# A fifth slot for two of sixteen loaded blocks in an adjacency network, laid where two high halves come later

## The chip, the cores and the metric

The kernel runs on one core of a Trainium2 chip. The metric is the device time of one execution in microseconds, lower is better. The engines are PE (matmuls), DVE, ACT and POOL (elementwise work), and SP, which here only issues transfers and waits.

## The reference, cut to what matters

`x` is 2048x256, `adj` a sparse symmetric-pattern matrix of 2048x2048 in float32. Six graph layers, then one normed layer:

```python
h = maximum(layernorm(x), 0)
for W in (W1, ..., W6):           # widths 128, 128, 64, 128, 128, 256
    h = relu(adj @ (h @ W))
x = x + h
h = maximum(layernorm(x), 0)
adj_hat = adj + eye; d = adj_hat.sum(1) ** -0.5
x = x + relu((d[:, None] * adj_hat * d[None, :]) @ h @ W7)
```

## The kernel before, in words

The matrix stays in SBUF for the whole kernel as two float16 halves, `at_hi` and `at_lo`, each 128 partitions x 16 blocks x 2048. The first stage, the first 80 us or so, loads the transposed matrix in 16 blocks of 128 rows (1 MB, float32, block c), and does four things with each block while its float32 form is there:

- `column_sums(c)` on ACT (L392): absolute values in bfloat16 with their sum per partition. They are written into a free piece of `at_lo`, or for blocks 12 and 13 into `z_hi` and `z_lo`.
- `column_scale(c)` on POOL (five tiny steps, L342 to L346; on DVE from block 12 on, L606 to L609): a power of two for the block, `ascale`.
- `high_halves(c)` on ACT (L399) and then `low_halves(c)` on DVE (L623): the two float16 halves.
- `columns(c)` on PE (L1053): layer 1's product with the float32 block, four of 512 columns, which the trace shows as eight matmuls. For blocks 12 to 15 it is `last_columns`, part by part.

The float32 form lies in `ring`, which has CG = 4 slots; block c takes slot c % 4. SP issues the load of block c >= 4 only when `columns(c - 4)` and `low_halves(c - 4)` have ended (semaphores `l1_mm` and `a_lo`). SP's queue also holds, behind block 12's load, the writing out of the turned scales (`tab_rows_out`), and behind block 13's their reading back to all partitions (`tab_rows_in`), before blocks 14 and 15.

Each engine's order is written out by hand. On PE the products of a block stand between the small work of layer 1's input: `transposes(p)` turns the normed rows of piece p (piece 4 is blocks 8 to 11, piece 5 blocks 12 to 15), DVE's `hT_taken(p)` (L615, for p of 4 and 5) copies them out of PSUM, and `first_z(p)` (L1047) multiplies them by W1. The copy `hT` has no buffer of its own: it is the last 512 float16 columns of each block of `at_hi`. `row_sums` (L1071) adds the absolute values of four blocks (two at the end), `tab_rows(g)` (L1081) turns four blocks' scales, which ACT's `tab_copy` (L405) takes out. ACT's queue has `tab_copy(0)` and `tab_copy(1)` right behind `high_halves(8)`.

At the end of the stage DVE's queue is `low_halves(12)`, `column_scale(14)`, `low_halves(13)`, `evacuate(1, 0)` (L649: `zT` <- `acc` times `tabrow`); PE's `small_a(1, 0)` (L1143) waits for that `zT`, and behind it stands the rest of PE's queue. `zT` (128 x 512 float32) is first written by `evacuate(1, 0)`. From there on all layers are PE's products with short work of the other engines between.

Of the kernel before, what the change touches and what calls it, by code (L numbers as in the profile page):

```python
# [23 lines left out]
P = 128  # L24
F32 = mybir.dt.float32
# [4 lines left out]
ACT = mybir.ActivationFunctionType  # L30
# [19 lines left out]
def adjacency_net(nc, x, adj, adj_t, w1, small, w6, w7, out):  # L50
    N, D = out.shape
    NC = N // P
    H = w1.shape[1] // 2
    Q = small.shape[1] - 3 * P
    IT = 512
    G = N // IT
    CG = IT // P
# [5 lines left out]
    with ExitStack() as ctx:  # L63
        def sb(name, shape, dt):
            return ctx.enter_context(nc.sbuf_tensor(name, shape, dt))

        def sem(name):
            return ctx.enter_context(nc.semaphore(name))

        at_hi = sb("at_hi", [P, NC, N], F16)  # L70
        at_lo = sb("at_lo", [P, NC, N], F16)
        ring = sb("ring", [P, CG, N], F32)
# [6 lines left out]
        zT = sb("zT", [P, IT], F32)  # L79
# [20 lines left out]
        ascale = sb("ascale", [P, NC], F32)  # L100
# [32 lines left out]
        W1 = wts[:, 0:2 * P].rearrange("p (h n) -> p h n", h=2)  # L133
# [11 lines left out]
        hT = at_hi[:, :, N - IT:N].bitcast(F32)  # L145
# [21 lines left out]

        plus_eye = zT[:, :].rearrange("p (c n) -> p c n", c=CG)

        def abs_of(c):  # L170
            if c in (NC - 4, NC - 3):
                return abs_h[c % 2]
            return at_lo[:, c + CG if c < NC - CG else 2 * NC - 3 - c, :].bitcast(BF16)

        def z1_of(c):
            return z1_h[c // (NC // 2)][:, c % (NC // 2), :]
# [3 lines left out]
        work01 = work[:, 0:2, :].rearrange("p b n -> p (b n)")  # L180
# [3 lines left out]

        pieces = ((0, 1), (1, 2), (2, 4), (4, 8), (8, 12), (12, 16))
        x_in = [sem(f"x_in{p}") for p in range(len(pieces) - 1)]
        row_in = [sem(f"row_in{s}") for s in range(CG)]
        w_first = sem("w_first")
        w_in = sem("w_in")
        w_late = sem("w_late")  # L190
# [11 lines left out]
        hT_mm = sem("hT_mm")  # L202
        hT_done = sem("hT_done")
        z1_mm = sem("z1_mm")
        z1_ready = sem("z1_ready")
        l1_mm = sem("l1_mm")
# [13 lines left out]
        a_lo = sem("a_lo")  # L220
# [31 lines left out]
        @block.sync  # L252
        def _(sp):
            def load_x(p):
                a, b = X_PIECES[p]
                sp.dma_start(xs[:, a:b, :].rearrange("p c f -> p (c f)"),
                             x[a * P * D:b * P * D].rearrange("(p n) -> p n", p=P)).then_inc(x_in[p], 16)

            def load_columns(c):
                sp.dma_start(ring[:, c % CG, :], adj_t[c * P:(c + 1) * P, :]).then_inc(row_in[c % CG], 16)  # L260

            load_x(0)
            sp.dma_start(wts[:, 0:2 * P], w1).then_inc(w_first, 16)
            load_columns(0)
            load_x(1)
            load_columns(1)
            load_x(2)
            load_columns(2)
            sp.dma_start(wts[:, 2 * P:5 * P + Q], small).then_inc(w_in, 16)
            load_columns(3)  # L270
            load_x(3)
            load_x(4)
            sp.dma_start(w6s[:, :], w6).then_inc(w_late, 16)
            def tab_rows_out(g):

                sp.wait_ge(tab_cast, g + 1)
                sp.dma_start(tab_rows_dram[g * CG:(g + 1) * CG, :],
                             tab_turned[:, g // 2, g % 2 * P:g % 2 * P + P]).then_inc(tab_out[g], 16)

            def tab_rows_in(g):  # L280

                sp.wait_ge(tab_out[g], 16)
                sp.dma_start(tabrow[:, g * IT:(g + 1) * IT],
                             tab_rows_dram[g * CG:(g + 1) * CG, :].rearrange("c p -> (c p)").unsqueeze(0).to_broadcast(
                                 [P, IT])).then_inc(tab_in[g], 16)

            for c in range(CG, NC):
                sp.wait_ge(l1_mm, c - CG + 1)
                sp.wait_ge(a_lo, c - CG + 1)
                load_columns(c)  # L290
                if c == 12:
                    tab_rows_out(0)
                    tab_rows_out(1)
                if c == 13:
                    tab_rows_in(0)
                    tab_rows_in(1)
            for g in range(2, G):
                tab_rows_out(g)
                tab_rows_in(g)
            sp.dma_start(w7s[:, :, :].rearrange("p h n -> p (h n)"), w7).then_inc(w_late, 16)  # L300
            sp.wait_ge(acc_done, G)
            sp.wait_ge(a_lo, NC)
            for b in range(NC):
                if b >= 2:
                    sp.wait_ge(deg_row, b - 1)
                sp.dma_start(again[b % 2], adj[b * P:(b + 1) * P, :]).then_inc(again_in[b % 2], 16)
            stores = [CG * g for g in range(G)] + [NC - 2, NC - 1, NC]
            for c, d in zip(stores, stores[1:]):
                sp.wait_ge(o_done, d)
                sp.dma_start(out_v[:, c:d, :], xs[:, c:d, :]).then_inc(stored, 16)  # L310
            sp.wait_ge(stored, 16 * (len(stores) - 1))
# [67 lines left out]
        def _(act):  # L379
# [6 lines left out]

            def column_sums(c):

                act.wait_ge(row_in[c % CG], 16 * (c // CG) + 16)
                if c >= NC - 2:  # L390
                    act.wait_ge(r_mm, 3)
                nc.scalar.activation(abs_of(c), ring[:, c % CG, :], ACT.Abs,  # L392
                                     accum_out=rowsum[:, c:c + 1]).then_inc(abs_done, 1)

            def high_halves(c):

                act.wait_ge(a_scale, c + 1)
                act.wait_ge(z1_mm, [k for k, (a, b) in enumerate(pieces) if a <= c < b][0] + 1)
                nc.scalar.activation(at_hi[:, c, :], ring[:, c % CG, :], ACT.Copy,  # L399
                                     scale=ascale[:, c:c + 1]).then_inc(a_hi, 1)  # L400

            def tab_copy(g):
# [5 lines left out]
            hT_copy(0)  # L408
            hT_copy(1)
            column_sums(0)  # L410
            for c in range(NC - 1):
                column_sums(c + 1)
# [11 lines left out]
                if c == NC - 3:  # L424
                    tab_copy(2)
            high_halves(NC - 1)

            def z_bank(l, it, width):
# [111 lines left out]
        def _(dve):  # L540
# [70 lines left out]
            def hT_taken(p):  # L611

                a, b = pieces[p]
                dve.wait_ge(hT_mm, p + 1)
                nc.vector.tensor_copy(hT[:, a:b, :], work01[:, 0:(b - a) * D].rearrange(  # L615
                    "p (c f) -> p c f", c=b - a)).then_inc(hT_done, 1)

            def low_halves(c):

                dve.wait_ge(a_hi, c + 1)  # L620
                if c >= CG:
                    dve.wait_ge(r_mm, c // CG if c < NC - 2 else 5)
                nc.vector.scalar_tensor_tensor(out=at_lo[:, c, :], in0=ring[:, c % CG, :], scalar=ascale[:, c:c + 1],  # L623
                                               in1=at_hi[:, c, :], op0=ALU.mult, op1=ALU.subtract).then_inc(a_lo, 1)

            def last_tab_copy():
# [389 lines left out]
        def _(pe):  # L1016
# [20 lines left out]
            def first_z(p):  # L1037

                a, b = pieces[p]
                pe.wait_ge(hT_done, p + 1)  # L1040
                if p == 0:
                    pe.wait_ge(w_first, 16)
                else:
                    pe.wait_ge(z1_ready, p)
                for c in range(a, b):
                    for h in range(2):
                        last = nc.tensor.matmul(work[:, 3, (c - a) * P:(c - a + 1) * P],  # L1047
                                                hT[:, c, h * P:(h + 1) * P], W1[:, h, :], start=h == 0, stop=h == 1)
                last.then_inc(z1_mm, 1)

            def first_product(c, it):

                return nc.tensor.matmul(acc[:, it * IT:(it + 1) * IT], z1_of(c),  # L1053
                                        ring[:, c % CG, it * IT:(it + 1) * IT], start=c == 0, stop=c == NC - 1)

            def columns(c):

                pe.wait_ge(row_in[c % CG], 16 * (c // CG) + 16)
                for k, (a, b) in enumerate(pieces):
                    if a == c:  # L1060
                        pe.wait_ge(z1_ready, k + 1)
                for it in range(G):
                    last = first_product(c, it)
                last.then_inc(l1_mm, 1)
# [175 lines left out]
            def last_columns(its, cs):  # L1240

                for c in cs:
                    pe.wait_ge(row_in[c % CG], 16 * (c // CG) + 16)
                for it in its:
                    for c in cs:
                        done = first_product(c, it)
                    if cs[-1] == NC - 1:
                        done.then_inc(acc_done, 1)
# [125 lines left out]
```

## Time and profile before

| | us |
|---|---|
| median of 3 runs | 368.58 (368.31 to 369.06) |
| the profiled execution | 367.59 |
| its span | 365.6 |
| PE busy in the span | 359.1 |
| DVE / ACT / POOL busy | 171.9 / 144.9 / 40.8 |
| granted clock of TensorE | 1.00, so 2.4 GHz, throughout |

The profiled execution has 2.0 us outside its span. Busy times are of one execution; a row of the timeline gives the start, the duration, the engine, the line and what was written from what, and in brackets how long the engine had stood idle and what ended that.

### The profile page before, as it was taken

The page shows a single profiled execution, that of the slowest core. Times are in us where ns is not written, and L with a number is a line of the kernel's source. Part 1 is how long each engine was busy: PE and PEld are TensorE (multiplying, and loading weights), DVE is VectorE, ACT ScalarE, POOL GpSimd, SP SyncE. Part 2 cuts the span into 40 slices and gives each one's busy share as a digit, 9 for nine tenths or more (in the row PEclk, how much of TensorE's full clock was granted, in tenths as well). Part 3 has the DMA queues.
Part 4 walks back from the last instruction along what each step waited for, and adds up shares of the span by engine and source line. Part 5 has one row for each costly group of instructions (what it writes and reads, how often), then busy time and mean ns, then how long its engine had stood idle before and what let it go on. Part 6 is the DMA issues. An engine that isn't in the chain of part 4 may idle for free.

```text
span 365.6 us, 4920 instructions
## 1 busy us (share of the span) xinstructions
PE 359.1 (98%) x1856; PEld 178.5 (49%) x1856; DVE 171.9 (47%) x388; ACT 144.9 (40%) x172; POOL 40.8 (11%) x90
## 2 busy tenths in 40 slices
PE   7999999999999999999999999999999999999995
PEld 6554545355444444444544444544554555545552
DVE  3688788699522154454360531156756510500102
ACT  3799898961334565545610000123142120200101
POOL 2435644000000000000003001011101000000000
PEclk9999999999999999999999999999999999999999
DMA  8967757624166546436000000000000010010101
GB/s 301 418 238 248 276 194 249 231 59 149 82 229 231 221 173 230 183 116 228 2 0 0 0 0 3 0 0 2 1 0 2 0 57 2 0 57 2 57 2 57
DMA packets 8675, 39.30 MB, mean 107 GB/s; under 512 B 848, under 2 KB 3792, under 8 KB 4560
## 3 DMA queue, kind: packets, MB, share of 16 engines
q1 hardware_dynamic: 8656, 39.03, 29.3%
q8 instruction: 13, 0.21, 0.2%
q14 instruction: 6, 0.05, 0.0%
HBM read 36.93 MB, written 2.10 MB: 107 GB/s over the span
## 4 chain that ended last, share of the span: by engine, by line
PE 91%; ACT 3%; DMA 2%; issue 2%; DVE 2%; POOL 0%; POOLq 0%; DVEq 0%; ACTq 0%; SPq 0%
PE acc L1100 19%; PE acc L1101 19%; PE acc L1102 19%; PE acc L1053 10%; PE acc L1126 8%; PE acc L1131 4%; DMA ring<-in_adj_t 2%; PE work L1047 2%; ACT at_hi L399 1%; ACT at_lo L392 1%; PE acc L1143 1%; PE work L1020 1%; PE work L1151 1%; PE work L1152 1%; PE work L1150 1%
## 5 line engine op out<-in xcount | busy, mean ns | idle before, releaser
L1100 PE MATMUL acc<-at_lo,z_hi 128*128 128x512 f16 (+1 forms) x256 | 97.0, 379 | 0.0
L1101 PE MATMUL acc<-at_hi,z_lo 128*128 128x512 f16 (+1 forms) x256 | 97.0, 379 | 0.0
L1102 PE MATMUL acc<-at_hi,z_hi 128*128 128x512 f16 (+1 forms) x256 | 97.0, 379 | 0.0
L623 DVE SCALAR_TENSOR_TENSOR at_lo<-ring,ascale,at_hi 128x2048 f16<-128x2048 f32 x16 | 37.6, 2347 | 7.6 <-ACT at_hi L399 7.5
L1102 PEld LDWEIGHTS acc<-at_hi,z_hi 128*128 128x128 f16 x256 | 25.1, 98 | 30.2
L1100 PEld LDWEIGHTS acc<-at_lo,z_hi 128*128 128x128 f16 x256 | 25.1, 98 | 28.3 <-issue 0.4
L1101 PEld LDWEIGHTS acc<-at_hi,z_lo 128*128 128x128 f16 x256 | 25.1, 98 | 28.0
L399 ACT ACTIVATE at_hi<-ring,ascale 128x2048 f16<-128x2048 f32 x16 | 31.8, 1990 | 0.6 <-POOL ascale L346 0.6
L1126 PE MATMUL acc<-at_hi,z_hi 128*128 128x512 f16 x128 | 31.2, 380 | 0.0
L447 ACT ACTIVATE ring<-ring 128x2048 f32<-128x2048 f32 x16 | 30.4, 1901 | 0.0
L1053 PE MATMUL acc<-ring,z_lo 128*128 128x512 f32 x64 | 29.3, 597 | 0.0
L1053 PE MATMUL acc<-ring,z_hi 128*128 128x512 f32 x64 | 29.1, 600 | 0.2 <-DVE z_hi L597 0.2
L392 ACT ACTIVATE at_lo<-ring 128x2048 bf16<-128x2048 f32 x14 | 26.6, 1901 | 3.3 <-DMA ring<-in_adj_t 3.3
L990 DVE SCALAR_TENSOR_TENSOR ring<-acc,sc,ring 128x512 f16<-128x512 f32 x7 | 5.3, 751 | 45.1 <-ACT ring L520 45.1
L1100 PE MATMUL acc<-at_lo,ring 128*128 128x512 f16 x64 | 24.3, 379 | 0.0
L1101 PE MATMUL acc<-at_hi,ring 128*128 128x512 f16 x64 | 24.3, 379 | 0.0
L1102 PE MATMUL acc<-at_hi,ring 128*128 128x512 f16 x64 | 24.3, 379 | 0.0
L520 ACT ACTIVATE ring<-acc,sc 128x512 f16<-128x512 f32 x7 | 4.8, 687 | 48.8 <-PE acc L1102 48.8
L649 DVE SCALAR_TENSOR_TENSOR zT<-acc,tabrow 128x512 f32<-128x512 f32 x12 | 8.3, 688 | 31.9 <-PE acc L1102 31.3
L1126 PEld LDWEIGHTS acc<-at_hi,z_hi 128*128 128x128 f16 x128 | 11.3, 98 | 15.5 <-issue 4.3
L1053 PEld LDWEIGHTS acc<-ring,z_hi 128*128 128x128 f32 x64 | 11.6, 190 | 13.2 <-issue 13.0
L1053 PEld LDWEIGHTS acc<-ring,z_lo 128*128 128x128 f32 x64 | 11.4, 190 | 12.7 <-issue 11.8
(227 smaller groups left out, 411.7 us busy)
## 6 DMA issues: line engine op xcount, KB each, us to landing
ring<-in_adj_t SPq DMA_DIRECT2D x16, 1024.0 KB, 4.9
ring<-in_adj SPq DMA_DIRECT2D x16, 1024.0 KB, 4.8
xs<-in_x SPq DMA_DIRECT2D x3, 512.0 KB, 13.2
out<-xs SPq DMA_DIRECT2D x3, 512.0 KB, 2.9
xs<-in_x SPq DMA_DIRECT2D x2, 256.0 KB, 4.6
tabrow<-tab_rows SPq DMA_DIRECT2D x4, 128.0 KB, 4.8
w7s<-in_w SPq DMA_DIRECT2D x1, 256.0 KB, 3.7
out<-xs SPq DMA_DIRECT2D x1, 256.0 KB, 2.2
```

The source lines that it names most:

```text
L392: nc.scalar.activation(abs_of(c), ring[:, c % CG, :], ACT.Abs, accum_out=rowsum[:, c:c + 1]).then_inc(abs_done, 1)
L399: nc.scalar.activation(at_hi[:, c, :], ring[:, c % CG, :], ACT.Copy, scale=ascale[:, c:c + 1]).then_inc(a_hi, 1)
L447: nc.scalar.activation(again[b % 2], again[b % 2], ACT.Copy, accum_out=degree[:, b:b + 1]).then_inc(deg_row, 1)
L623: nc.vector.scalar_tensor_tensor(out=at_lo[:, c, :], in0=ring[:, c % CG, :], scalar=ascale[:, c:c + 1], in1=at_hi[:, c, :], op0=ALU.mult, ...
L649: ins = nc.vector.scalar_tensor_tensor(out=d, in0=src, scalar=0.0, in1=t, op0=ALU.max, op1=ALU.mult)
L1047: last = nc.tensor.matmul(work[:, 3, (c - a) * P:(c - a + 1) * P], hT[:, c, h * P:(h + 1) * P], W1[:, h, :], start=h == 0, stop=h == 1)
L1053: return nc.tensor.matmul(acc[:, it * IT:(it + 1) * IT], z1_of(c), ring[:, c % CG, it * IT:(it + 1) * IT], start=c == 0, stop=c == NC - 1)
L1100: nc.tensor.matmul(out_, zh, b, start=first, stop=False)
L1101: nc.tensor.matmul(out_, zl, a, start=False, stop=False)
L1102: return nc.tensor.matmul(out_, zh, a, start=False, stop=last)
L1126: nc.tensor.matmul(out_, z_hi[:, (l - 1) % 2, j, :], at_hi[:, j, i], start=j == 0, stop=False)
L1131: done = nc.tensor.matmul(out_[half, :], z_hi[:, (l - 1) % 2, j, 0:Q], at_lo[:, j, i], start=False, stop=j >= NC - 2)
```

## The change: what it does

Blocks 4 and 9 go to a fifth slot, `spare_slot`, which is the memory of `at_hi` for blocks 14 and 15 read as 2048 float32: those two high halves are written last. The slots by block are now 0 1 2 3 4 0 1 2 3 4 0 1 2 3 0 1, so block 4 waits for no slot, blocks 5 to 9 for the block five before, blocks 10 to 13 also for the block five before, and blocks 14 and 15 for the block four before, as they did.

Since `hT` of blocks 14 and 15 lay in that memory, `hT_taken(5)` writes these two into `zT` instead, in a copy of its own, and `first_z(5)` reads them there. Three waits are added on ACT: `column_sums` of blocks 12 and 13 wait for the sixth group of transposes (`hT_mm` >= 6), and `high_halves(14)` waits for block 9's reader on PE and on DVE (`l1_mm`, `a_lo` >= 10).

```diff
+        SLOT = (0, 1, 2, 3, 4, 0, 1, 2, 3, 4, 0, 1, 2, 3, 0, 1)
+        spare_slot = at_hi[:, NC - 2:NC, :].rearrange("p c n -> p (c n)").bitcast(F32)
+
+        def raw(c):
+            return spare_slot if SLOT[c] == CG else ring[:, SLOT[c], :]
+
+        def landed(c):
+            return row_in[SLOT[c]], 16 * SLOT[:c + 1].count(SLOT[c])
+
+        def slot_before(c):
+            return max((k for k in range(c) if SLOT[k] == SLOT[c]), default=None)
+
+        def hT_of(c):
+            return zT[:, (c - NC + 2) * D:(c - NC + 3) * D] if c >= NC - 2 else hT[:, c, :]
...
-        row_in = [sem(f"row_in{s}") for s in range(CG)]
+        row_in = [sem(f"row_in{s}") for s in range(CG + 1)]
...
-                sp.dma_start(ring[:, c % CG, :], adj_t[c * P:(c + 1) * P, :]).then_inc(row_in[c % CG], 16)
+                sp.dma_start(raw(c), adj_t[c * P:(c + 1) * P, :]).then_inc(landed(c)[0], 16)
...
-                sp.wait_ge(l1_mm, c - CG + 1)
-                sp.wait_ge(a_lo, c - CG + 1)
+                if slot_before(c) is not None:
+                    sp.wait_ge(l1_mm, slot_before(c) + 1)
+                    sp.wait_ge(a_lo, slot_before(c) + 1)
...
-                act.wait_ge(row_in[c % CG], 16 * (c // CG) + 16)
+                act.wait_ge(*landed(c))
+                if c in (NC - 4, NC - 3):
+                    act.wait_ge(hT_mm, 6)
...
                 act.wait_ge(a_scale, c + 1)
+                if c == NC - 2:
+                    act.wait_ge(l1_mm, 10)
+                    act.wait_ge(a_lo, 10)
...
-                nc.vector.tensor_copy(hT[:, a:b, :], work01[:, 0:(b - a) * D].rearrange(
-                    "p (c f) -> p c f", c=b - a)).then_inc(hT_done, 1)
+                turned = work01[:, 0:(b - a) * D]
+                if p == 5:
+                    nc.vector.tensor_copy(zT[:, :], turned[:, 2 * D:4 * D])
+                    b, turned = NC - 2, turned[:, 0:2 * D]
+                nc.vector.tensor_copy(hT[:, a:b, :], turned.rearrange("p (c f) -> p c f", c=b - a)).then_inc(hT_done, 1)
...
-                                                hT[:, c, h * P:(h + 1) * P], W1[:, h, :], start=h == 0, stop=h == 1)
+                                                hT_of(c)[:, h * P:(h + 1) * P], W1[:, h, :], start=h == 0, stop=h == 1)
```

The other lines of the diff put `raw(c)` in the place of `ring[:, c % CG, :]` and `landed(c)` in the place of the old semaphore and count, on ACT, DVE and PE.

SP's queue from the last of the early loads to block 14 and 15, before (`ring<-in_adj_t` is a block's load, `tab_rows` and `tabrow` the turned scales):

```order
L273 DMA w6s<-in_w 128x256
L260 DMA ring<-in_adj_t 128x2048 [waits a_lo,l1_mm] x9
L277 DMA tab_rows<-w7s 4x128 [waits tab_cast] x2
L260 DMA ring<-in_adj_t 128x2048 [waits a_lo,l1_mm]
L283 DMA tabrow<-tab_rows 128x512 [waits tab_out0]
L283 DMA tabrow<-tab_rows 128x512 [waits tab_out1]
L260 DMA ring<-in_adj_t 128x2048 [waits a_lo,l1_mm] x2
```

and now:

```order
L288 DMA w6s<-in_w 128x256
L275 DMA at_hi<-in_adj_t 128x2048
L275 DMA ring<-in_adj_t 128x2048 [waits a_lo,l1_mm] x4
L275 DMA at_hi<-in_adj_t 128x2048 [waits a_lo,l1_mm]
L275 DMA ring<-in_adj_t 128x2048 [waits a_lo,l1_mm] x3
L292 DMA tab_rows<-w7s 4x128 [waits tab_cast] x2
L275 DMA ring<-in_adj_t 128x2048 [waits a_lo,l1_mm]
L298 DMA tabrow<-tab_rows 128x512 [waits tab_out0]
L298 DMA tabrow<-tab_rows 128x512 [waits tab_out1]
L275 DMA ring<-in_adj_t 128x2048 [waits a_lo,l1_mm] x2
```

The order of the transfers is the same; block 4's load has lost its wait, and the counts in the waits of blocks 5 to 13 are one block lower.

DVE's queue from `low_halves(8)` to `column_scale(12)`, before:

```order
L623 SCALAR_TENSOR_TENSOR at_lo<-ring,ascale,at_hi 128x2048 [waits r_mm,a_hi]
L615 COPY at_hi<-work 128x4x256 [waits hT_mm]
L623 SCALAR_TENSOR_TENSOR at_lo<-ring,ascale,at_hi 128x2048 [waits r_mm,a_hi] x2
L597 TENSOR_SCALAR z_lo<-work,rstd 128x128 [waits z1_mm,ln_pow]
L597 TENSOR_SCALAR z_lo<-work,rstd 128x128 x3
L606 TENSOR_SCALAR colz<-rowsum 128x1 [waits a_scale,abs_done]
```

and now:

```order
L647 SCALAR_TENSOR_TENSOR at_lo<-ring,ascale,at_hi 128x2048 [waits r_mm,a_hi]
L638 COPY zT<-work 128x512 [waits hT_mm]
L640 COPY at_hi<-work 128x2x256
L647 SCALAR_TENSOR_TENSOR at_lo<-at_hi,ascale 128x2048 [waits r_mm,a_hi]
L647 SCALAR_TENSOR_TENSOR at_lo<-ring,ascale,at_hi 128x2048 [waits r_mm,a_hi]
L618 TENSOR_SCALAR z_lo<-work,rstd 128x128 [waits z1_mm,ln_pow]
L618 TENSOR_SCALAR z_lo<-work,rstd 128x128 x3
L627 TENSOR_SCALAR colz<-rowsum 128x1 [waits a_scale,abs_done]
```

One copy of 1024 columns has become two of 512, and `low_halves(9)` behind them reads block 9 from the fifth slot.

## Rows read from the trace of the kernel before

**Rows 1.** The page, busy time of each engine with its share of the span.

```profile
PE 359.1 (98%) x1856; PEld 178.5 (49%) x1856; DVE 171.9 (47%) x388; ACT 144.9 (40%) x172; POOL 40.8 (11%) x90
```

**Rows 2.** Busy time by stretch: PE, PEld, DVE, ACT, POOL, granted clock, DMA share, GB/s.

```profile
60.00:64.00 4.00, 4.00 (x25) 1.40 (x23) 2.76 (x9) 3.39 (x4) 0.79 (x3) 1.00 0.82 286
64.00:68.00 4.00, 4.00 (x17) 1.49 (x16) 2.95 (x5) 3.13 (x4) 0.00 (x0) 1.00 1.02 379
...
72.00:76.00 4.00, 3.77 (x23) 1.88 (x22) 3.68 (x8) 4.00 (x4) 0.19 (x1) 1.00 0.24 33
```

**Rows 3.** Timeline of ACT: start, duration, what, and the idle time before it.

```profile
41.70 1.91 ACT L392 ACTIVATE at_lo<-ring 128x2048 bf16<-128x2048 f32 x1 [1.07 <-DMA ring<-in_adj_t]
...
43.62 1.99 ACT L399 ACTIVATE at_hi<-ring,ascale 128x2048 f16<-128x2048 f32 x1
...
49.99 0.42 ACT L405 ACTIVATE w7s<-work 4x128 bf16<-4x128 f32 x2 [0.60 <-PE work L1081]
...
58.37 1.91 ACT L392 ACTIVATE z_hi<-ring 128x2048 bf16<-128x2048 f32 x1 [0.39 <-DMA ring<-in_adj_t]
...
60.98 2.00 ACT L399 ACTIVATE at_hi<-ring,ascale 128x2048 f16<-128x2048 f32 x1 [0.61 <-POOL ascale L346]
...
67.64 1.91 ACT L392 ACTIVATE at_lo<-ring 128x2048 bf16<-128x2048 f32 x1 [0.87 <-DMA ring<-in_adj_t]
```

**Rows 4.** Timeline of PE's matmuls.

```profile
49.68 0.38 PE L1081 MATMUL work<-eye,ainv 128*4 128x128 f32 x2
...
73.72 0.61 PE L1071 MATMUL work<-at_lo,onesb 128*32 128x512 bf16 x8
74.57 1.16 PE L1143 MATMUL acc<-wts,zT 128*128 128x128 f32 x8 [0.23 <-DVE zT L649]
```

**Rows 5.** The chain that ended last: start, time in it, what.

```profile
45.23 0.98 PE work L1071 x16
...
60.44 7.17 DMA ring<-in_adj_t
```

**Rows 6.** Timeline of PE's weight loads, at block 14's last product and block 15's first.

```profile
69.08 0.19 PEld L1053 LDWEIGHTS acc<-ring,z_lo 128*128 128x128 f32 x1 [0.24 <-issue]
70.09 0.30 PEld L1053 LDWEIGHTS acc<-ring,z_lo 128*128 128x128 f32 x2 [0.82 <-DMA ring<-in_adj_t]
```

**Rows 7.** Timeline of DVE.

```profile
18.05 2.35 DVE L623 SCALAR_TENSOR_TENSOR at_lo<-ring,ascale,at_hi 128x2048 f16<-128x2048 f32 x1
...
54.41 1.22 DVE L615 COPY at_hi<-work 128x1024 f32<-128x1024 f32 x1 [1.19 <-PE work L1033]
55.55 2.34 DVE L623 SCALAR_TENSOR_TENSOR at_lo<-ring,ascale,at_hi 128x2048 f16<-128x2048 f32 x1
...
58.02 2.35 DVE L623 SCALAR_TENSOR_TENSOR at_lo<-ring,ascale,at_hi 128x2048 f16<-128x2048 f32 x1
...
63.02 2.35 DVE L623 SCALAR_TENSOR_TENSOR at_lo<-ring,ascale,at_hi 128x2048 f16<-128x2048 f32 x1 [1.17 <-ACT at_hi L399]
...
71.57 2.35 DVE L623 SCALAR_TENSOR_TENSOR at_lo<-ring,ascale,at_hi 128x2048 f16<-128x2048 f32 x1 [1.35 <-ACT at_hi L399]
73.84 0.68 DVE L649 SCALAR_TENSOR_TENSOR zT<-acc,tabrow 128x512 f32<-128x512 f32 x1
```

**Rows 8.** Timeline of POOL.

```profile
18.14 2.31 POOL L344 TENSOR_TENSOR colz<-colk,colz 128x1 f32<-128x1 f32 x1
...
43.15 0.19 POOL L346 TENSOR_TENSOR ascale<-mirror,ainv 128x1 int32<-128x1 int32 x1
...
58.00 0.19 POOL L343 TENSOR_SCALAR colk<-rowsum 128x1 f32<-128x1 f32 x1
58.27 2.14 POOL L344 TENSOR_TENSOR colz<-colk,colz 128x1 f32<-128x1 f32 x1
...
60.76 0.19 POOL L346 TENSOR_TENSOR ascale<-mirror,ainv 128x1 int32<-128x1 int32 x1
```

**Rows 9.** Timeline of SP's queue, the issue of block 15's load.

```profile
65.44 0.33 SPq L260 DMA_DIRECT2D ring<-in_adj_t  x1
```

More of the change, by code:

```diff
@@ L387, in column_sums @@
             def column_sums(c):
-                act.wait_ge(row_in[c % CG], 16 * (c // CG) + 16)
+                act.wait_ge(*landed(c))
+                if c in (NC - 4, NC - 3):
+                    act.wait_ge(hT_mm, 6)
                 if c >= NC - 2:
                     act.wait_ge(r_mm, 3)
-                nc.scalar.activation(abs_of(c), ring[:, c % CG, :], ACT.Abs,
+                nc.scalar.activation(abs_of(c), raw(c), ACT.Abs,
                                      accum_out=rowsum[:, c:c + 1]).then_inc(abs_done, 1)
@@ L397, in high_halves @@
                 act.wait_ge(a_scale, c + 1)
+                if c == NC - 2:
+                    act.wait_ge(l1_mm, 10)
+                    act.wait_ge(a_lo, 10)
                 act.wait_ge(z1_mm, [k for k, (a, b) in enumerate(pieces) if a <= c < b][0] + 1)
-                nc.scalar.activation(at_hi[:, c, :], ring[:, c % CG, :], ACT.Copy,
+                nc.scalar.activation(at_hi[:, c, :], raw(c), ACT.Copy,
                                      scale=ascale[:, c:c + 1]).then_inc(a_hi, 1)
@@ L622, in low_halves @@
                     dve.wait_ge(r_mm, c // CG if c < NC - 2 else 5)
-                nc.vector.scalar_tensor_tensor(out=at_lo[:, c, :], in0=ring[:, c % CG, :], scalar=ascale[:, c:c + 1],
+                nc.vector.scalar_tensor_tensor(out=at_lo[:, c, :], in0=raw(c), scalar=ascale[:, c:c + 1],
                                                in1=at_hi[:, c, :], op0=ALU.mult, op1=ALU.subtract).then_inc(a_lo, 1)
@@ L1053, in first_product @@
                 return nc.tensor.matmul(acc[:, it * IT:(it + 1) * IT], z1_of(c),
-                                        ring[:, c % CG, it * IT:(it + 1) * IT], start=c == 0, stop=c == NC - 1)
+                                        raw(c)[:, it * IT:(it + 1) * IT], start=c == 0, stop=c == NC - 1)
             def columns(c):
-                pe.wait_ge(row_in[c % CG], 16 * (c // CG) + 16)
+                pe.wait_ge(*landed(c))
                 for k, (a, b) in enumerate(pieces):
@@ L1242, in last_columns @@
                 for c in cs:
-                    pe.wait_ge(row_in[c % CG], 16 * (c // CG) + 16)
+                    pe.wait_ge(*landed(c))
                 for it in its:
```

## The prediction

> **What bounds the kernel now.** I read the page's busy times first, then the busy time by stretch, then each engine's timeline over the first 80 us, where the change acts. PE is busy for 359.1 of 365.6 us [rows 1]. In the loading stage it is just as full: 4.00 of 4 us in the stretches in which ACT has gaps, at a granted clock of 1.00 (2.4 GHz); only the stretch from 72 to 76 shows 3.77 [rows 2]. So the stage is not paced by the loads or by ACT, although ACT has most of the visible waits for loads: 1.07 us at block 8, 0.39 at block 12, 0.87 at block 14 [rows 3]. A load that comes sooner is worth what PE waits less.
>
> PE itself loses time at two places late in the stage. One is block 15's first product. The weight load before it starts at 69.08, one such step of PE takes 0.43 (the 0.19 of the row and the 0.24 before it), so the step behind would have followed at 69.51 and its matmul at 69.94. The row shows 70.09, with two loads in a row, the second of which takes another 0.11 before the regular steps go on: 70.20 against 69.94, a loss of **0.26** [rows 6]. The other is `small_a(1, 0)`. Sixteen matmuls of `row_sums` take 0.98 in the chain, so the eight that start at 73.72 last 0.49 and PE could go on at 74.21; it goes on at 74.57, when `zT` is there. A loss of **0.36** [rows 4, 5]. A later loss of PE that the bracketed waits show depends on what PE itself did just before, and moves with it.
>
> **The gain at blocks 8 and 12 is taken by other waits.** Block 8's load now waits for block 3 and not 4, and is there long before ACT wants it: ACT gets to `column_sums(8)` at 41.70 - 1.07 = 40.63. The next thing, `high_halves(7)`, needs POOL's scale, which ends at 43.15 + 0.19 = 43.34 [rows 8]; it began at 43.62 [rows 3], so 1.07 shrinks to about 0.25. What is left goes at `tab_copy(0)`: it waited 0.60 for PE's turned scales, which follow `columns(8)` at 49.68 [rows 3, 4], and will now wait 0.85. From 49.99 on ACT is where it was. At block 12 ACT starts at 57.98 and not 58.37, but `high_halves(11)` behind it waited 0.61 for POOL's scale, ended at 60.95 [rows 3, 8], and that depends on `column_sums(11)`, which lies behind `tab_copy`. It waits 1.0 then. The new wait of `column_sums(12)` for the transposes costs nothing: these ended before DVE's copy began at 54.41 [rows 7]. Behind that wait stands all of ACT's queue, which is why it would matter. `high_halves(14)` waits for readers of block 9 that ended at about 57.9 [rows 7], over 15 us before; it is 0, or a few hundredths for the further semaphores on an engine that PE does not wait for then.
>
> **Block 14: the gain that stays.** Its load was issued at 60.44 and took 7.17 [rows 5], against 70.09 - 65.44 = 4.65 for block 15's [rows 6, 9], since block 13's load, which waited for block 9's low halves (55.55 + 2.34 = 57.89), and the two reads of `tabrow` were issued right before. Block 13 now waits for block 8, whose low halves ended when DVE went idle at 54.41 - 1.19 = 53.22 [rows 7]: they go 4.7 us sooner. Block 14's load keeps its condition, block 10's low halves, 58.02 + 2.35 = 60.37 [rows 7]. With a free queue it lands at 60.44 + 4.65 = 65.1, before ACT wants it at 67.64 - 0.87 = 66.77 [rows 3]. The 0.87 goes, `high_halves(13)` ends 0.87 sooner, DVE's `low_halves(13)` starts at 70.70 and not 71.57, and `evacuate(1, 0)` at 72.97 and not 73.84 [rows 7]. `zT` is there at 73.65, before 74.21. **PE gets back 0.36.** What is late next is PE itself.
>
> **Block 15: unchanged, or later.** Its load waits for `low_halves(11)` as before, 63.02 + 2.35 = 65.37 [rows 7], so it is issued at 65.44 and lands at 70.09. That chain is `high_halves(11)` at 60.98, held by POOL's scale of block 11. The 0.26 stays as long as that scale is where it was.
>
> **The split copy.** A copy of 512 columns out of PSUM has its nearest row in `evacuate`, 0.68 [rows 7]. Neighbours on DVE overlap by 54.41 + 1.22 - 55.55 = 0.08, so the two take 2 x 0.60 = 1.20 where one took 1.14: +0.06, and `low_halves(9)` starts at 55.61 and ends at 57.95. From below: no less than 1.14. From above: 2 x 0.68 = 1.36, +0.22. PE's `first_z(5)` waits for this copy, but stands behind `columns(10)`, eight steps of 0.43 after transposes that end before 54.41: about 57.8, 2 us behind the copies' end. `low_halves(10)` waits for ACT until 57.98 anyway and stays at 58.02. What the 0.06 touches is POOL. Its scale of block 11 has to get its steps in between `low_halves` 9 and 10: a step began at 58.00, the next, at 58.27, took 2.14 in place of 0.19, until `low_halves(10)` was over [rows 7, 8]. Now `low_halves(9)` ends 0.06 later, so the step of 58.00 begins at 58.06, 0.04 after `low_halves(10)`. That it passes has a near row: it passed 0.02 before such a start. That it does not has one too: at 18.14, 0.09 behind the start at 18.05, a step took 2.31 [rows 7, 8]. I take that it passes, since 0.04 is nearer by a little.
>
> **Other parts.** The new first load of block 4 stands behind all early ones in SP's queue and waits for nothing that they wait for: 0. The low halves, absolute values and products that read the fifth slot have the same shapes: 0. If they were slower, ACT and DVE have slack, and PE would show it at once in its 0.43 a step. Sum: -0.36. The profiled execution goes from 367.59 to **367.2**, and the median of the runs, 0.99 above it, from 368.58 to **368.2**.
>
> **Rivals.**
> *POOL's step is caught.* Then the scale of block 11 ends not at 60.95 but 0.27 later (one more step, 58.00 to 58.27, comes behind `low_halves(10)`) [rows 8]. `high_halves(11)`, `low_halves(11)` and block 15's load are 0.27 later, PE comes to `small_a(1, 0)` at 74.48 in place of 74.57: -0.09, 368.5. The Trainium skill, page "SBUF — State Buffer", section "Who interferes with whom", says that a DVE instruction with two SBUF inputs and a GpSimd one that reads SBUF contend, and that whichever issues first holds the shared ports for all of its instruction. By that rule a step at 58.06 is caught; the row at 18.14 agrees, and the step 0.02 ahead of its DVE neighbour passed as it says.
> *Both of PE's waits go.* If block 15's load also came 0.26 sooner (a shorter landing with an empty queue): -0.62, 368.0. Against it: its landing was already the short one.
> *Slower: the POOL chain slips further.* If the first of the five steps does not get in between either, the scale is 0.54 later, block 15 too, and PE comes to `small_a(1, 0)` at 74.75: +0.18, 368.8. This decides the sign from a slip of 0.36 on. If POOL were kept out through DVE's next group as well, to about 61.4, the slip is some 1.5 and the time +1.2, 369.8. For it: the two `low_halves` now lie back to back. Against: POOL's steps have so far always got in between.
> *ACT paces the stage after all.* Then its waits for loads go, 1.07 + 0.39 + 0.87 = 2.3: 366.3. Against it stands that PE is full and ACT also waits for PE.
> *The change does not do what it says.* The reads of `tabrow` or the landing of block 14 stay where they were, and nothing moves: 368.6.
>
> **How the numbers follow.** Forecast 0.45; step caught 0.27; both waits 0.07; slower 0.07 at 368.8 and 0.02 at 369.8; ACT 0.03; nothing 0.09. The runs before lie from 0.27 below to 0.48 above their median. The range reaches from the case of both waits, 368.0 less 0.27, to 368.8 with half of that upper scatter: 367.7 to 369.1. It leaves out ACT, the far slower case and some scatter. A difference of 0.2% is 0.74 us, about what a measurement of this kernel can tell from no change. All likely cases lie within it: faster by more, 0.08 (ACT, and scatter on the better cases); slower by more, 0.05; within, 0.87.
>
> **What would show it.** In the trace of the changed kernel: ACT's waits for loads at blocks 8, 12 and 14 gone; the wait of `tab_copy(0)` for PE at 0.85 and `high_halves(11)` still behind POOL's scale at about 60.98; PE's wait for block 15 there (0.26, or 0.53 with the step caught); no wait of PE for `zT`; `evacuate(1, 0)` at about 73. I am wrong if PE has a new wait before 69 us, if a product from the fifth slot is longer than one from the ring, or if block 14 lands after 66.8.

## Result, and the profile after

| | before | changed kernel |
|---|---|---|
| median of 21 runs each | 369.65 us (368.31 to 372.91) | 367.99 us (367.03 to 370.11) |
| ratio | | 0.9951, 95% interval 0.9936 to 0.9966 |
| profiled execution, its span | 367.59, 365.6 | 367.11, 365.3 |

The changed kernel is faster: the ratio is 0.49% below 1, and 1.66 us lie between the medians. The time of 367.99 lies in the forecast range and on the forecast side, but the gain is over four times the 0.36 that the sum gave, and the whole interval lies beyond the 0.2% (0.74 us) that I had called about what can be told from no change. The traces alone differ by only 0.3 us in their spans. Both facts have to be explained.

The page of the changed kernel, and its busy time by stretch (PE, PEld, DVE, ACT, POOL, granted clock, DMA share, GB/s), against [rows 1, 2]:

```profile
span 365.3 us, 4923 instructions
...
PE 358.2 (98%) x1856; PEld 177.5 (49%) x1856; DVE 172.0 (47%) x389; ACT 144.7 (40%) x172; POOL 41.5 (11%) x90
```

```profile
64.00:68.00 4.00, 4.00 (x18) 1.56 (x17) 2.95 (x5) 4.00 (x4) 0.00 (x0) 1.00 0.43 127
68.00:72.00 4.00, 3.55 (x9) 1.32 (x8) 2.94 (x5) 4.00 (x5) 0.90 (x1) 1.00 0.36 150
72.00:76.00 4.00, 4.00 (x24) 2.08 (x23) 2.93 (x9) 4.00 (x4) 0.38 (x1) 1.00 0.18 33
```

PE's gap between 72 and 76 has gone (3.77 before, 4.00 now), and a larger one stands between 68 and 72 (3.55), where the trace of before had this:

```profile
68.00:72.00 4.00, 4.00 (x14) 1.64 (x11) 2.06 (x5) 4.00 (x5) 0.38 (x1) 1.00 0.35 147
```

ACT's timeline, against [rows 3]:

```profile
42.93 2.00 ACT L420 ACTIVATE at_hi<-ring,ascale 128x2048 f16<-128x2048 f32 x1 [0.85 <-POOL ascale L362]
...
49.55 0.42 ACT L426 ACTIVATE w7s<-work 4x128 bf16<-4x128 f32 x2 [0.83 <-PE work L1105]
...
57.45 1.89 ACT L410 ACTIVATE z_hi<-ring 128x2048 bf16<-128x2048 f32 x1
...
60.83 2.00 ACT L420 ACTIVATE at_hi<-ring,ascale 128x2048 f16<-128x2048 f32 x1 [1.39 <-POOL ascale L362]
...
66.52 1.89 ACT L410 ACTIVATE at_lo<-ring 128x2048 bf16<-128x2048 f32 x1
```

The three waits for loads (1.07, 0.39, 0.87) are gone, and in their place stand waits for POOL and PE: 0.85 at `high_halves(7)`, 0.83 at `tab_copy(0)`, 1.39 at `high_halves(11)`. Block 14 starts at 66.52 without a wait.

DVE's timeline and POOL's, against [rows 7, 8]:

```profile
57.58 2.35 DVE L647 SCALAR_TENSOR_TENSOR at_lo<-ring,ascale,at_hi 128x2048 f16<-128x2048 f32 x1
...
70.43 2.35 DVE L647 SCALAR_TENSOR_TENSOR at_lo<-ring,ascale,at_hi 128x2048 f16<-128x2048 f32 x1 [0.99 <-ACT at_hi L420]
72.70 0.68 DVE L673 SCALAR_TENSOR_TENSOR zT<-acc,tabrow 128x512 f32<-128x512 f32 x1
```

```profile
57.63 2.35 POOL L359 TENSOR_SCALAR colk<-rowsum 128x1 f32<-128x1 f32 x1
...
60.60 0.19 POOL L362 TENSOR_TENSOR ascale<-mirror,ainv 128x1 int32<-128x1 int32 x1
```

POOL's step at 57.63 began 0.05 behind the second low half and was held for 2.35: the rival on POOL happened. PE's weight loads and matmuls, against [rows 4, 6]:

```profile
68.64 0.19 PEld L1077 LDWEIGHTS acc<-ring,z_lo 128*128 128x128 f32 x1 [0.24 <-issue]
70.11 0.30 PEld L1077 LDWEIGHTS acc<-ring,z_lo 128*128 128x128 f32 x2 [1.28 <-DMA ring<-in_adj_t]
```

```profile
73.74 0.61 PE L1095 MATMUL work<-at_lo,onesb 128*32 128x512 bf16 x8
74.28 1.16 PE L1167 MATMUL acc<-wts,zT 128*128 128x128 f32 x8
```

`small_a(1, 0)` no longer waits for `zT`: it follows `row_sums` by 74.28 - 73.74 = 0.54, with no wait named, where it was 74.57 - 73.72 = 0.85. At block 15 the step after 68.64 was due at 69.50 and counts from 70.22: 0.72 lost, where it was 0.26.

**Two spans, one stage.** From the start of `columns(0)` to that of `small_a(1, 0)` the trace of before has 74.57 - 8.10 = 66.47, that of the changed kernel 74.28 - 7.66 = 66.62. In this pair the stage is 0.15 longer: PE lost 0.46 more at block 15 (0.72 against 0.26) and 0.85 - 0.54 = 0.31 less at `zT`. The span is shorter only since PE started block 0 0.44 sooner, and both traces issue the same transfers ahead of block 0. So the gain of the medians had to be looked for in other executions.

### The profile page after: what moved, and what is told of

It is laid out like the page before. It is cut to its first block, busy times and chain, and to the rows that moved or that the text cites. A ratio compares the mean times of both kernels' runs of the same rounds, so it can differ in the third digit from the quotient of the medians.

```text
span 365.3 us, 4923 instructions
## 1 busy us (share of the span) xinstructions
PE 358.2 (98%) x1856; PEld 177.5 (49%) x1856; DVE 172.0 (47%) x389; ACT 144.7 (40%) x172; POOL 41.5 (11%) x90
## 4 chain that ended last, share of the span: by engine, by line
PE 91%; DMA 3%; ACT 2%; DVE 1%; POOL 1%; issue 1%; SPq 0%; ACTq 0%; DVEq 0%
PE acc L1124 19%; PE acc L1125 19%; PE acc L1126 19%; PE acc L1077 11%; PE acc L1150 8%; PE acc L1155 4%; DMA ring<-in_adj_t 3%; PE work L1071 1%; ACT at_hi L420 1%; PE acc L1167 1%; PE work L1175 1%; PE work L1176 1%; PE work L1174 1%; PE work L1095 1%; ACT at_lo L410 1%
## 5 line engine op out<-in xcount | busy, mean ns | idle before, releaser
L647 DVE SCALAR_TENSOR_TENSOR at_lo<-ring,ascale,at_hi 128x2048 f16<-128x2048 f32 x14 | 32.9, 2348 | 7.2 <-ACT at_hi L420 7.1
L420 ACT ACTIVATE at_hi<-ring,ascale 128x2048 f16<-128x2048 f32 x14 | 27.8, 1990 | 2.2 <-POOL ascale L362 2.2
L1077 PE MATMUL acc<-ring,z_lo 128*128 128x512 f32 x56 | 25.7, 598 | 0.4 <-DMA ring<-in_adj_t 0.4
L1077 PE MATMUL acc<-ring,z_hi 128*128 128x512 f32 x56 | 25.5, 599 | 0.6 <-DMA ring<-in_adj_t 0.4
L410 ACT ACTIVATE at_lo<-ring 128x2048 bf16<-128x2048 f32 x12 | 22.8, 1898 | 1.6 <-DMA ring<-in_adj_t 1.6
L461 ACT ACTIVATE z_hi<-work,mm 128x512 f32 x4 | 2.7, 687 | 36.9 <-PE work L1209 36.9
L1155 PE MATMUL acc<-at_lo,z_hi 128*64 128x512 f16 x128 | 16.5, 384 | 0.0
```

The source lines that it names most:

```text
L410: nc.scalar.activation(abs_of(c), raw(c), ACT.Abs, accum_out=rowsum[:, c:c + 1]).then_inc(abs_done, 1)
L420: nc.scalar.activation(at_hi[:, c, :], raw(c), ACT.Copy, scale=ascale[:, c:c + 1]).then_inc(a_hi, 1)
L647: nc.vector.scalar_tensor_tensor(out=at_lo[:, c, :], in0=raw(c), scalar=ascale[:, c:c + 1], in1=at_hi[:, c, :], op0=ALU.mult, op1=ALU.subt ...
L1155: done = nc.tensor.matmul(out_[half, :], z_hi[:, (l - 1) % 2, j, 0:Q], at_lo[:, j, i], start=False, stop=j >= NC - 2)
```

## The experiments

Each trace below is split in three: the start of `columns(0)`; the stage from there to `small_a(1, 0)`; and the rest of the span. A ratio is to the kernel before, run beside the version, with the 95% interval in brackets. Theory A: the landing of the loads varies from execution to execution, four slots let that reach PE, and five don't. Theory B: the difference is elsewhere.

**1. The kernel before, unchanged, three traces in all.** No edit.

> The kernel before once more, without an edit, to see how it varies. Theory A (the loads' landing varies from run to run, and with four slots the lateness of blocks 8, 12 and 14 reaches PE while with five it does not): same median as before, ratio 1.000, with a spread of some us; its trace, if from a slower execution, shows ACT's waits for loads longer than 1.07, 0.39 and 0.87, and a longer wait of PE for block 15 or for zT, by about as much as the span is above 365.6. Theory B (the 1.66 us come from elsewhere, after the loading stage): the longer span shows after 84 us.

Measured: 369.89 us, ratio 0.9999 (0.9969 to 1.0028), span of the trace 367.2.

> The kernel before a third time, for one more trace of it: theory A: from the start of columns(0) to small_a(1, 0) it takes 66.5 us and more (66.5 and 67.3 in the first two traces, 66.6 in the changed kernel's, 65.8 where no row was late), with the difference in ACT's waits for blocks 12 and 14 and PE's for block 15. Rival: a constant 66.5, and the spread of the span from the start alone.

Measured: 369.15 us, ratio 0.9995 (0.9973 to 1.0017), span of the trace 366.7. The stage took 76.23 - 8.94 = 67.29 and 75.77 - 8.40 = 67.37, against 66.47 in the trace that I had predicted from. The rest of the span was 291.0, 291.0 and 290.9: theory B is out. ACT, then PE, in the first repeat:

```profile
60.79 1.91 ACT L392 ACTIVATE z_hi<-ring 128x2048 bf16<-128x2048 f32 x1 [1.96 <-DMA ring<-in_adj_t]
```

```profile
72.06 3.70 PE L1053 MATMUL acc<-ring,z_lo 128*128 128x512 f32 x8 [1.12 <-DMA ring<-in_adj_t]
```

Block 12's load, issued at 54.26, was used 6.53 later in place of 5.07; block 15 then went out at 67.14, and PE stood for it. In the second repeat it came by another way:

```profile
26.15 1.91 ACT L392 ACTIVATE at_lo<-ring 128x2048 bf16<-128x2048 f32 x1 [0.36 <-DMA ring<-in_adj_t]
...
42.66 1.91 ACT L392 ACTIVATE at_lo<-ring 128x2048 bf16<-128x2048 f32 x1 [1.25 <-DMA ring<-in_adj_t]
...
68.69 1.91 ACT L392 ACTIVATE at_lo<-ring 128x2048 bf16<-128x2048 f32 x1 [1.61 <-DMA ring<-in_adj_t]
```

```profile
71.59 3.70 PE L1053 MATMUL acc<-ring,z_lo 128*128 128x512 f32 x8 [0.89 <-DMA ring<-in_adj_t]
```

Block 4 came late too, 0.36, and block 8 1.25; at `tab_copy(0)` ACT no longer waited, so its 0.60 of slack was used up. Block 14 took 68.69 - 60.75 = 7.94, and block 15, issued at 65.75, 5.84 in place of 4.65.

**2. The moved rows alone.** Four slots, everything else of the change.

```diff
-        SLOT = (0, 1, 2, 3, 4, 0, 1, 2, 3, 4, 0, 1, 2, 3, 0, 1)
+        SLOT = (0, 1, 2, 3) * 4
```

> The last turned rows in zT and the added waits, but four slots as before. Theory A: no gain, and up to 0.27 us slower where POOL's step for block 11's scale is caught behind the second of the two low halves; ratio 1.000 to 1.002. Theory B (the moved rows or the other placement of tiles bring it): ratio about 0.995.

Measured: 369.61 us, ratio 1.0006 (0.9973 to 1.0039), stage 67.77. The moved rows bring nothing that can be measured.

**3. The fifth slot for block 4 alone.**

```diff
-        SLOT = (0, 1, 2, 3, 4, 0, 1, 2, 3, 4, 0, 1, 2, 3, 0, 1)
+        SLOT = (0, 1, 2, 3, 4, 0, 1, 2, 3, 0, 1, 2, 3, 0, 1, 2)
```

> The fifth slot used for block 4 alone: loads 5 to 8 wait for the block five before, all others for the block four before, as in the kernel before. Theory A: block 8's load is ahead of its use by 5 us, blocks 12 and 14 have waits of 0.4 and 0.9 us as before, so the ratio lies between that of the change (0.995) and 1, 0.997 to 0.999. If the gain hangs on the late blocks alone, it is 1.000 to 1.002.

Measured: 368.25 us, ratio 0.9967 (0.9939 to 0.9995), stage 67.05. ACT, and PE:

```profile
49.96 0.42 ACT L426 ACTIVATE w7s<-work 4x128 bf16<-4x128 f32 x2 [0.83 <-PE work L1105]
...
68.18 1.91 ACT L410 ACTIVATE at_lo<-ring 128x2048 bf16<-128x2048 f32 x1 [1.37 <-DMA ring<-in_adj_t]
```

```profile
70.62 3.70 PE L1077 MATMUL acc<-ring,z_lo 128*128 128x512 f32 x8 [0.44 <-DMA ring<-in_adj_t]
...
75.12 1.16 PE L1167 MATMUL acc<-wts,zT 128*128 128x128 f32 x8 [0.25 <-DVE zT L673]
```

ACT has its slack at `tab_copy(0)`, while block 14 is late again and PE waits for `zT` again. The median is most of the way down; the interval does not separate it from the whole change. The one traced stage does not show where that comes from: at 67.05 it is as long as the mean of the three traces of before (67.04).

**4. One load made late, in both kernels.** The edit in the kernel before; in the changed kernel the count is 6.

```diff
+                if c == 8:
+                    sp.wait_ge(l1_mm, 7)
                 load_columns(c)
```

> The kernel before with block 8's load held back until columns(6) has ended (39.9 in the trace in place of 36.97: 2.9 us later). Theory A (with four slots a late load reaches PE): ACT starts column_sums(8) about 2.9 us later, gets 0.6 back at tab_copy, so that block 15's load is 1 to 2.3 us later and PE waits that much more for it: 1 to 2.5 us slower than before, ratio 1.003 to 1.007. Rival (PE's queue has room for late loads, and the gain of the change is from elsewhere): ratio 1.000.

> The changed kernel with block 8's load held back until columns(5) has ended (35.1 in place of 31.7: 3.4 us later). Theory A: it lands at about 40, when ACT wants it; nothing is later, and the time is that of the changed kernel, ratio 0.995 to 0.996. Rival: the changed kernel loses by a late load as the kernel before does, 1 us or more, ratio 0.998 or above.

Measured: before with a late block 8: 371.33 us, ratio 1.0077 (1.0047 to 1.0108), stage 68.87. The changed kernel with a late block 8: 367.74 us, ratio 0.9959 (0.9940 to 0.9979), stage 66.31. ACT in the first:

```profile
45.30 1.91 ACT L394 ACTIVATE at_lo<-ring 128x2048 bf16<-128x2048 f32 x1 [4.14 <-DMA ring<-in_adj_t]
```

Counted from `columns(0)`, the edit issues block 8's load at 32.00 in place of 28.87 with four slots, and at 27.70 in place of 23.64 with five: 3.1 and 4.1 us late, a little more than was meant. With four slots the late load costs 1.9 us, by the medians of executions taken side by side (371.33 and 369.44). With five it costs nothing: 367.74 against 367.99 and 367.81 for the changed kernel. Nothing else differs from the kernels that the two are compared with, so this pair shows the sensitivity: late loads reach the time with four slots and not with five. How often and by how much loads are late without the edit it does not show; the traces do that only in part, see below.

**5. Block 4's early issue taken back.**

```diff
+                if c == 4:
+                    sp.wait_ge(a_lo, 1)
                 if slot_before(c) is not None:
```

> The changed kernel with block 4's load held until block 0's low halves are done, as in the kernel before, so that nothing is issued in the first 20 us that was not issued there; blocks 5 to 13 keep their lead of one block. Theory A: as the changed kernel, ratio 0.995. Rival (the gain is from the early issue, which lets the start or blocks 0 to 4 come sooner): back to 0.998 or above.

Measured: 368.16 us, ratio 0.9965 (0.9941 to 0.9989), stage 66.62. ACT:

```profile
26.61 1.91 ACT L412 ACTIVATE at_lo<-at_hi 128x2048 bf16<-128x2048 f32 x1 [0.40 <-DMA at_hi<-in_adj_t]
...
50.72 0.42 ACT L428 ACTIVATE w7s<-work 4x128 bf16<-4x128 f32 x2 [0.32 <-PE work L1107]
```

Block 4 is 0.40 late, as in the second repeat of before, but here the wait at `tab_copy(0)` shrinks from 0.83 to 0.32 and takes it up. So the early issue is not the gain, as far as the interval tells; what is left of the slots' effect is the lead of the blocks behind it.

**6. Block 11's scale on DVE, in both kernels.**

```diff
-            for c in range(NC - 4):
+            for c in range(NC - 5):
                 column_scale(c)
...
+                if c == 10:
+                    column_scale(11)
                 low_halves(c)
```

> The changed kernel with the scale of block 11 on DVE, between the low halves of blocks 9 and 10, in the place of POOL, so that no step of it can be held by a low half. If the POOL step caught at 57.63 (2.35 us) is what makes block 15 late for PE (0.72 us in the trace), the scale is ready at about 58.0 in place of 60.8, high_halves(11) starts at about 59.4, block 15 lands near 68.7, PE has no wait for it: 0.6 to 0.7 us less than the changed kernel, ratio to the kernel before 0.993. If block 15's landing is set by the transfer itself and not by that chain: no difference to the changed kernel, 0.995.

> The kernel before with the scale of block 11 on DVE and four slots. Theory A: the POOL steps no longer hold block 15, but blocks 8, 12 and 14 are as late as before and reach PE through ACT: between 0 and 0.6 us less than before, ratio 0.998 to 1.000. Rival (POOL's scale alone is what costs, the slots add nothing): ratio as with both, 0.9944.

> The changed kernel once more, without an edit, for a second trace and more times beside the kernel of the next run. Theory A: ratio 0.995 to 0.996; in the trace no wait of ACT for blocks 8, 12 and 14, and PE's wait for block 15 (0.7 us lost) with POOL's step caught at the start of the second low half.

> The changed kernel with block 11's scale on DVE once more, on the same chip as the changed kernel: 0.5 to 0.8 us less than it, ratio to the kernel before 0.993 to 0.994. If the first result of it (367.42) was scatter: as the changed kernel.

Measured: the changed kernel with this edit 367.42 us, ratio 0.9944 (0.9911 to 0.9976), and again 367.15, 0.9937 (0.9916 to 0.9958). Beside the latter, the changed kernel as it is: 367.81, 0.9963 (0.9944 to 0.9981). The kernel before with the edit: 368.99, 1.0008 (0.9987 to 1.0029). DVE, ACT and PE in the second trace with five slots:

```profile
57.82 0.15 DVE L627 TENSOR_SCALAR colz<-rowsum 128x1 f32<-128x1 f32 x1
```

```profile
59.74 1.99 ACT L420 ACTIVATE at_hi<-ring,ascale 128x2048 f16<-128x2048 f32 x1
```

```profile
68.17 5.32 PE L1079 MATMUL acc<-ring,z_lo 128*128 128x512 f32 x12
73.96 1.16 PE L1169 MATMUL acc<-wts,zT 128*128 128x128 f32 x8
```

`high_halves(11)` starts at 59.74 and waits for nothing, block 15's load is issued at 64.45, and PE's twelve matmuls run through: stage 65.81 and 65.91. Against the changed kernel run beside it (367.81) that is 0.66 us less, as expected from PE's 0.72. This version has the lowest median of all. With four slots the same edit gains nothing that can be measured: what it frees, the late rows take (its trace has waits of 1.07, 1.05 and 1.58 for blocks 8, 12 and 14, and a stage of 67.13).

**All traces.** "Over" is the stage above the shortest, 65.81, where PE waits for no row.

| kernel | columns(0) | stage | over | rest |
|---|---|---|---|---|
| before, three traces | 8.10, 8.94, 8.40 | 66.47, 67.29, 67.37 | 0.66, 1.48, 1.56 | 291.0, 291.0, 290.9 |
| moved rows alone | 8.75 | 67.77 | 1.96 | 291.0 |
| before, scale 11 on DVE | 8.78 | 67.13 | 1.32 | 291.0 |
| before, block 8 late | 8.41 | 68.87 | 3.06 | 291.0 |
| slot for block 4 only | 8.07 | 67.05 | 1.24 | 291.0 |
| changed, two traces | 7.66, 8.78 | 66.62, 66.54 | 0.81, 0.73 | 291.0, 291.0 |
| changed, block 8 late | 8.57 | 66.31 | 0.50 | 291.0 |
| changed, block 4 waits | 8.83 | 66.62 | 0.81 | 291.0 |
| changed, scale 11 on DVE, two | 8.08, 8.05 | 65.81, 65.91 | 0, 0.10 | 291.0, 290.9 |

With four slots "over" runs from 0.66 to 1.96 where no load was made late; with five, for blocks 4 and 9 both, from 0 to 0.81, the late load included (without block 11's scale on DVE, from 0.50). The trace on which the prediction stands is the best of the five with four slots.

**How much this explains.** Over the 93 executions of the kernel before that were run beside the experiments, the median time was 369.50 and the median span 367.5; over the changed kernel's 21 the span was 366.2: 1.3 of the 1.66. The time outside the span is the second piece: its median is 2.04 for before and 1.83 for the changed kernel, see the last section. The last 0.15 lies between the two sets of executions of before (369.65 and 369.50).

Of the 1.3, the traces put 0.46 on the stage (a mean of 67.04 against 66.58), and 0.26 on the start of `columns(0)` (8.48 against 8.22), which is scatter as far as these few traces tell. The rest is in no trace: the three traced executions of before have a mean span of 366.5, 1.0 below the median of the 93, so they show less than a usual execution. That the rest has the same cause as the 0.46 is what the late load in experiment 4 makes likely; it is not shown.

## Why the prediction came out as it did

- **PE bounds the stage, and a sooner load is worth what PE waits less.** Right: PE's waits for rows and `zT` account for nearly all of the stage's excess (in the first trace of before 0.26 and 0.31 of 0.66; only with block 8 held back on purpose did another wait of 0.80, for `z_lo`, join them), and the rest behind it stayed at 290.9 to 291.0 us.
- **The gains at blocks 8 and 12 are taken by other waits.** Right for that execution, to 0.02: `tab_copy(0)` waits 0.83 (0.85 foretold), `high_halves(7)` is held by POOL. Wrong as a value of 0: the 0.60 of slack at `tab_copy(0)` was there in one trace of before, 0.48 in the second and none in the third. Where it is used up, the lateness of block 8 goes on towards block 15.
- **Block 14: 0.36.** Right in kind, and slightly too large: the wait was 0.31, as `row_sums` without it takes 0.54 and not the 0.49 counted. The wait for `zT` is gone, `evacuate(1, 0)` began at 72.70 (about 73 foretold).
- **Block 15: unchanged, or later.** The 0 that went into the sum failed, both ways. In the trace PE lost 0.46 more: 0.29 from POOL's caught step, which was the rival (0.27 foretold), and 0.17 from a landing of 4.82 in place of 4.65. With that rival's step the prediction's own sum was -0.09 and not -0.36. In the other traces with four slots block 15 took 4.92 to 5.84 from issue to use, where block 14 ahead of it had taken 7.62 to 8.48 in three of them; with five slots 4.74 to 4.83 in the traces in which PE waited for it. I had called 4.65 "already the short one" from a single row, and so gave the clearing of the queue ahead of it no value.
- **The split copy, +0.06.** Right: the copies began at 53.97 and `low_halves(9)` at 55.17, 1.20 where it was 1.14. That POOL's step would pass was the wrong choice. It began 0.05 and 0.04 behind the low half in the two traces of the changed kernel and was held in both; with block 8 late it began 0.05 behind and passed. These are the rows, DVE's and POOL's, of the last:

```profile
58.49 2.38 DVE L649 SCALAR_TENSOR_TENSOR at_lo<-ring,ascale,at_hi 128x2048 f16<-128x2048 f32 x1
```

```profile
58.54 0.19 POOL L361 TENSOR_SCALAR colk<-rowsum 128x1 f32<-128x1 f32 x1
58.81 2.10 POOL L362 TENSOR_TENSOR colz<-colk,colz 128x1 f32<-128x1 f32 x1
```

  ACT waited 1.13 for the scale there and 1.39 in the two others, 0.26 for one step (0.27 foretold). The Trainium skill, page "SBUF — State Buffer", section "Who interferes with whom", lets the one that issues first hold the ports; the two held steps agree, and the one that passed shows that a start 0.05 behind in the trace does not yet settle which came first.
- **The median is the trace plus 0.99.** This is the term that was mis-sized. I carried the difference between the profiled execution and the median over as a constant. For the kernel before it was 2.06 once there were 21 executions (369.65 less 367.59). In the changed kernel it is 0.88 in one trace and -0.33 in the other (368.14, where the median beside it was 367.81). In the two repeats of before the traced span was 1.35 longer on average than in the trace that I had predicted from: 0.86 of it was the stage, where loads were late, and 0.57 the start of `columns(0)` (the rest was 0.08 shorter). Lateness of this kind is what the fifth slot kept from the time in experiment 4. 0.36 was foretold and 1.66 measured, and 0.87 on no measurable change was far too sure. Three runs of before had looked narrow (368.31 to 369.06); their median, 368.58, is itself 1.07 below that of 21.
- **The absolute times: luck.** 367.99 lies in the range because two errors met: the 368.58 that I counted from was 1.07 too low, and the gain was 1.30 larger than foretold. The profiled 367.11 came next to the 367.2 foretold because block 0 started 0.44 sooner, while the stage was not 0.36 shorter but 0.15 longer.

## What to carry to other kernels

The worth of a buffer is not the wait that one trace shows. Ask how far ahead each load lands of its use; where that is near zero, a late transfer is paid as far as it exceeds the slack in the chain behind it (here 1.9 of 3.1 us), and the mean gain of one more slot can be larger than what the best execution loses. When the profiled execution is faster than the median, look for what varies before treating the difference as a constant; a load made late on purpose measures the sensitivity with a single edit.

## What the runs showed of the hardware that was not expected

- The same 1 MB load took 4.75 to 6.53 us from issue to use where nothing was queued right ahead of it (block 12), and 6.72 to 8.48 behind block 13's load and the two 128 KB reads of `tabrow` (block 14, in the traces with four slots in which ACT waited for it, and with the fifth slot for block 4 only).
- The time outside the span depends on the kernel: a median of 2.02 to 2.05 in the six sets of executions that load nothing into the fifth slot, and 1.81 to 1.88 in the seven that do, of 6 to 93 executions each. The moved rows alone leave it at 2.04. Its cause was not looked for; it is 0.2 of the 1.66 us.
- In 10 of the 93 executions of before TensorE's mean granted clock was 0.994 or 0.995 in place of 0.998 to 1.000, and these took 370.2 to 372.8 us; so it was in 1 of the changed kernel's 21 (370.1 us). Their cause is not in any trace here. Without them the medians are 369.23 and 367.90, so they make up some 0.2 of the difference between the two sets (1.51), and most of the upper ends of the ranges.
- `columns(0)` starts between 7.66 and 8.94, though the same transfers are issued ahead of block 0; this scatter of the start goes into the time in full and belongs to both kernels. Whether it differs between them stays open.
